# A graph layer on one core: tile 0's x loaded alone, its h made on VectorE, the first two chunks multiplied natively

### What is the reference?

```python
def _layernorm(x, axis=-1, eps=1e-05):
    m = jnp.mean(x, axis=axis, keepdims=True)
    v = jnp.var(x, axis=axis, keepdims=True)
    return (x - m) / jnp.sqrt(v + eps)

def _L0_gnn_ref(x, adj, W, b):
    neigh = adj @ x
    W_self = W[:, :F_IN]
    W_neigh = W[:, F_IN:]
    return x @ W_self.T + neigh @ W_neigh.T + b

h = jnp.maximum(_layernorm(x, axis=-1), 0.0)
x = x + _L0_gnn_ref(h, adj, L0_gnn_W, L0_gnn_b)
```

### What does the change do?

The first transfer is tile 0 of x alone, then half of chunk 0, then the other three tiles, then the rest of chunk 0. VectorE makes h of tile 0 by itself, from `(x - mean)`, cut at zero and scaled; the square root takes `eps` and the factor 4 inside ScalarE's activation, so `var_eps` is only computed for tile 0. Chunks 0 and 1 are both multiplied natively with that h, and there is no cast or low part for them. The twelve warming products on a zeroed `a_lo` become three native ones (512, 512 and 128 columns) on a constant of zeros that need no memset of the kernel's own. Tiles 0 to 3 are one part of `h_hi` and `h_lo`; statistics, inversions and relus of the early tiles move to other chunks. The scales and shifts are stored after chunk 123, and the first row is read back after chunk 127, four chunks later, where before both were together after chunk 122. Declarations of names and semaphores and a few lines that only repeat these changes are left out below.

```diff
--- before.py
+++ after.py
@@ -46,27 +46,28 @@
-X_AT = {2: 1, 8: 2, 16: 3} | {8 * g - 12: g for g in range(4, GROUPS)}
-GATHER = {8: (8, 10), 9: (10, 11), 10: (11, 12), 14: (12, 13), 16: (13, 14), 17: (14, 16)}
+X_AT = {2: 1, 8: 2, 17: 3} | {8 * g - 12: g for g in range(4, GROUPS)}
+GATHER = {8: (8, 11), 9: (11, 12), 16: (12, 13), 17: (13, 14), 18: (14, 16)}
 GATHER.update({2 * a - 12 + 2 * n: (a + n, a + n + 1) for a in range(4 * PER, TILES, PER) for n in range(PER)})
-EPS_AT = {2: 4, 3: 10, 4: 17} | {i: 2 * BATCHES[i][0] - 6 for i in range(5, len(BATCHES))}
-INVERT_AT = {2: 5, 3: 12, 4: 19} | {i: 2 * BATCHES[i][0] - 5 for i in range(5, len(BATCHES))}
-PARTS = [(0, 1), (1, 2), (2, 4)] + [(a, a + PER) for a in range(PER, TILES, PER)]
+INVERT_AT = {i: 2 * BATCHES[i][0] - 4 for i in range(3, len(BATCHES))}
+PARTS = [(a, a + PER) for a in range(0, TILES, PER)]
 AHEAD = 2 * PER
-NORMAL_AT = {t: 2 * a - 2 if t < a + PER // 2 else 2 * a - 1 for a, b in PARTS[3:] for t in range(a, b)}
-NORMS_AT = 122
+NORMAL_AT = {4: 2, 5: 4, 6: 6, 7: 7, 8: 13, 9: 14, 10: 14, 11: 15}
+NORMAL_AT.update({a + n: 2 * a - 2 + n // 2 for a in range(3 * PER, TILES, PER) for n in range(PER)})
+NORMS_AT = 123
+ROW_AT = 127
 CONSTS_AT = 60
-WHOLE = ((0, PER), (2, PER))
+WHOLE = 2
 HALVED = 17
...
-    return () if c == 0 else ((0, 2),) if c == 1 else ((0, 2), (2, 4)) if c < HALVED else ((0, 4),)
+    return () if c < WHOLE else ((0, 2), (2, 4)) if c < HALVED else ((0, 4),)
...
@@ -175,7 +179,7 @@
             def load_chunk(c):
-                if RAW <= c < RAW + len(WHOLE):
+                if RAW <= c < RAW + WHOLE:
@@ -194,8 +198,12 @@
-            load_x(0)
-            for c in range(CHUNKS):
+            half = PER // 2 * BANK
+            sp.dma_start(base[:, 0:1, :], x[:, 0:1, :]).then_inc(x_first, 16)
+            sp.dma_start(raw[:, 0, 0:half], adj[0, :, 0:half]).then_inc(half_loaded, 16)
+            sp.dma_start(base[:, 1:PER, :], x[:, 1:PER, :]).then_inc(x_loaded[0], 16)
+            sp.dma_start(raw[:, 0, half:CHUNK], adj[0, :, half:CHUNK]).then_inc(raw_loaded[0], 16)
+            for c in range(1, CHUNKS):
                 if c in X_AT:
@@ -207,6 +215,7 @@
                     sp.wait_ge(norm_ready, len(BATCHES))
                     for n, place in enumerate((rstd, shift)):
                         sp.dma_start(norms[n, :].rearrange("(p t) -> p t", p=P), place[:]).then_inc(norms_stored, 16)
+                if c == ROW_AT:
                     sp.wait_ge(norms_stored, 2 * 16)
                     load_row(0)
                 for q in range(GROUPS):
@@ -242,39 +251,34 @@
                 act.wait_ge(raw_loaded[c % RAW], loads(c))
-                if c >= HI:
+                if c >= WHOLE + HI:
                     act.wait_ge(chunk_used, c - HI + 1)
...
                 a, b = BATCHES[i]
-                act.wait_ge(var_ready, i + 1)
-                nc.scalar.activation(std[:, a:b], var_eps[:, a:b], ACT.Sqrt).then_inc(std_ready, 1)
+                act.wait_ge(mean_var_ready, b)
+                nc.scalar.activation(std[:, a:b], mean_var[:, a:b, 1], ACT.Sqrt, bias=four_eps[:], scale=4.0).then_inc(std_ready, 1)
...
-            def high_of(t):
-                act.wait_ge(norm_ready, t + 1)
-                normal(h_hi[:, t, :], t).then_inc(h_hi_ready, 1)
-            def full_of(t):
-                act.wait_ge(norm_ready, t + 1)
-                normal(h[:, t, :], t).then_inc(h_ready, 1)
-            def normalise(t, k):
+            def normalise(t):
+                k = t // PER
                 a, b = PARTS[k]
-                if t == a:
-                    act.wait_ge(norm_ready, 1 + [n for n, (first, last) in enumerate(BATCHES) if first <= a < last][0])
+                if t == max(a, 1):
+                    act.wait_ge(norm_ready, k + 2)
                     if b > AHEAD:
-                        act.wait_ge(h_lo_ready, sum(last <= b - AHEAD for _, last in PARTS))
+                        act.wait_ge(h_lo_ready, k - 1)
                 mm = normal(h[:, t % AHEAD, :], t)
...
                     mm.then_inc(h_ready, 1)
+                    act.wait_ge(first_ready, 1)
                     act.wait_ge(h_ready, k + 1)
-                    nc.scalar.copy(h_hi[:, a:b, :], h[:, a % AHEAD:a % AHEAD + b - a, :]).then_inc(h_hi_ready, 1)
+                    nc.scalar.copy(h_hi[:, a:b, :], h[:, a % AHEAD:a % AHEAD + PER, :]).then_inc(h_hi_ready, 1)
@@ -288,25 +292,21 @@
+            act.wait_ge(four_eps_ready, 1)
             root(0)
-            full_of(0)
-            high_of(0)
             root(1)
-            high_of(1)
-            full_of(1)
-            cast(1, 0, 2)
-            normalise(2, 2)
-            normalise(3, 2)
+            for t in range(1, PER):
+                normalise(t)
+            root(2)
             for c in range(2, CHUNKS):
...
                     cast(c, first, last)
-                for i in range(2, len(BATCHES)):
+                for i in range(3, len(BATCHES)):
                     if c == INVERT_AT[i]:
                         root(i)
-                for k, (a, b) in enumerate(PARTS):
-                    for t in range(a, b):
-                        if c == NORMAL_AT.get(t):
-                            normalise(t, k)
+                for t in range(PER, TILES):
+                    if c == NORMAL_AT[t]:
+                        normalise(t)
                 if c == 80:
@@ -323,16 +323,13 @@
...
         def _(dve):
-            nc.vector.memset(a_lo[:, 1, 0:BANK].bitcast(F32), 0.0).then_inc(zeros_ready, 1)
+            nc.vector.memset(four_eps[:], 4.0 * EPS).then_inc(four_eps_ready, 1)
...
                 dve.wait_ge(hi_ready, count(c, last))
-                if c == 1:
-                    dve.wait_ge(warmed, 1)
-                elif c >= LO:
+                if c >= WHOLE + LO:
                     dve.wait_ge(chunk_used, c - LO + 1)
@@ -346,25 +343,39 @@
-            def add_eps(i):
+            def normalise_first():
+                v, y, s, u = var_eps[:], guess[:, 0:1], scratch[:, 0:1], h[:, AHEAD - 1, :]
+                dve.wait_ge(mean_var_ready, 1)
+                nc.vector.tensor_scalar(v, mean_var[:, 0:1, 1], EPS, 4.0, ALU.add, ALU.mult).then_inc(first_step, 1)
+                nc.vector.tensor_scalar(u, base[:, 0, :], mean_var[:, 0, 0:1], 0.0, ALU.subtract, ALU.max).then_inc(first_step, 1)
+                dve.wait_ge(std_ready, 1)
+                nc.vector.reciprocal(y, std[:, 0:1]).then_inc(first_step, 1)
+                dve.wait_ge(first_step, 3)
+                nc.vector.scalar_tensor_tensor(out=s, in0=v, scalar=y, in1=y, op0=ALU.mult, op1=ALU.mult).then_inc(first_step, 1)
+                dve.wait_ge(first_step, 4)
+                nc.vector.scalar_tensor_tensor(out=rstd[:, 0:1], in0=s, scalar=3.0, in1=y, op0=ALU.subtract,
+                                               op1=ALU.mult, reverse0=True).then_inc(first_step, 1)
+                dve.wait_ge(first_step, 5)
+                nc.vector.tensor_scalar(h[:, 0, :], u, rstd[:, 0:1], None, ALU.mult).then_inc(first_ready, 1)
+                nc.vector.scalar_tensor_tensor(out=shift[:, 0:1], in0=mean_var[:, 0:1, 0], scalar=-1.0,
+                                               in1=rstd[:, 0:1], op0=ALU.mult, op1=ALU.mult).then_inc(norm_ready, 1)
+            def invert(i):
                 a, b = BATCHES[i]
-                dve.wait_ge(mean_var_ready, b)
-                nc.vector.tensor_scalar(var_eps[:, a:b], mean_var[:, a:b, 1], EPS, 4.0, ALU.add, ALU.mult).then_inc(var_ready, 1)
-            def invert(i):
-                a, b = BATCHES[i]
-                v, y, s = var_eps[:, a:b], guess[:, a:b], scratch[:, a:b]
+                y, s = guess[:, a:b], scratch[:, a:b]
                 dve.wait_ge(std_ready, i + 1)
                 nc.vector.reciprocal(y, std[:, a:b]).then_inc(newton_step, 1)
-                dve.wait_ge(newton_step, 4 * i + 1)
-                nc.vector.tensor_tensor(s, v, y, ALU.mult).then_inc(newton_step, 1)
-                dve.wait_ge(newton_step, 4 * i + 2)
-                nc.vector.tensor_tensor(s, s, y, ALU.mult).then_inc(newton_step, 1)
-                dve.wait_ge(newton_step, 4 * i + 3)
+                dve.wait_ge(newton_step, 4 * i - 3)
+                nc.vector.scalar_tensor_tensor(out=s, in0=mean_var[:, a:b, 1], scalar=EPS, in1=y, op0=ALU.add,
+                                               op1=ALU.mult).then_inc(newton_step, 1)
+                dve.wait_ge(newton_step, 4 * i - 2)
+                nc.vector.scalar_tensor_tensor(out=s, in0=s, scalar=4.0, in1=y, op0=ALU.mult, op1=ALU.mult).then_inc(newton_step, 1)
+                dve.wait_ge(newton_step, 4 * i - 1)
                 nc.vector.scalar_tensor_tensor(out=rstd[:, a:b], in0=s, scalar=3.0, in1=y, op0=ALU.subtract,
                                                op1=ALU.mult, reverse0=True).then_inc(newton_step, 1)
-                dve.wait_ge(newton_step, 4 * i + 4)
+                dve.wait_ge(newton_step, 4 * i)
```

(80 more changed lines are left out.)

### Where does the old version spend its time?

The page is one execution under the profiler, slowest core; times in us unless marked ns, Lnnn a source line. Parts: engine busy times, 40 slices in busy tenths (PEclk is TensorE's granted clock), DMA queues, the critical chain, the costliest instruction groups (busy, mean ns, idle before and its releaser), DMA issues.

```text
span 730.2 us, 8421 instructions
## 1 busy us (share of the span) xinstructions
PE 725.9 (99%) x3178; PEld 597.8 (82%) x3178; DVE 675.5 (93%) x600; ACT 542.5 (74%) x404; POOL 56.9 (8%) x35
## 2 busy tenths in 40 slices
PE   9999999999999999999999999999999999999998
PEld 6888888888888888888888888888888888888886
DVE  6999999999999999998999999999999999999995
ACT  6888878788877888877777676677666766677763
POOL 0000000000000000001010220112202122012200
PEclk9999999999999999999999999999999999999999
DMA  9999999999999999997999999999999999999991
GB/s 370 420 418 422 420 419 401 394 393 410 384 416 402 393 399 384 400 402 313 422 418 395 403 386 387 379 392 392 383 383 385 396 364 404 380 389 386 386 388 63
DMA packets 43784, 281.83 MB, mean 386 GB/s; under 512 B 5376, under 2 KB 5888, under 8 KB 10976
## 3 DMA queue, kind: packets, MB, share of 16 engines
q1 hardware_dynamic: 42544, 277.37, 95.9%
q0 software_dynamic: 1200, 3.93, 1.3%
HBM read 277.02 MB, written 4.26 MB: 385 GB/s over the span
## 4 chain that ended last, share of the span: by engine, by line
PE 98%; DVE 1%; issue 1%; DVEq 0%
PE bank L489 31%; PE bank L477 31%; PE bank L481 31%; PE bank L525 1%; PE bank L468 1%; DVE a_lo L337 1%; PE bank L519 0%; PE bank L502 0%; PE bank L518 0%; PE bank L501 0%; PE bank L517 0%; PE bank L500 0%; DVE strip_sb L458 0%; DVE base L396 0%; DVE base L391 0%
## 5 line engine op out<-in xcount | busy, mean ns | idle before, releaser
L337 DVE TENSOR_TENSOR a_lo<-raw,a_hi 128x2048 fp32r<-128x2048 f32 (+1 forms) x270 | 587.8, 2190 | 38.7 <-PE bank L489 33.0
L247 ACT CAST a_hi<-raw 128x2048 fp32r<-128x2048 f32 (+1 forms) x270 | 488.8, 1816 | 159.6 <-PE bank L489 132.7
L477 PE MATMUL bank<-a_hi,h_hi 128*128 128x512 f32 x1018 | 275.1, 389 | 0.0
L481 PE MATMUL bank<-a_hi,h_lo 128*128 128x512 f32 x1018 | 274.6, 389 | 0.0
L489 PE MATMUL bank<-a_lo,h_hi 128*128 128x512 f32 x1018 | 272.9, 390 | 0.1
L489 PEld LDWEIGHTS bank<-a_lo,h_hi 128*128 128x128 f32 x1018 | 190.9, 188 | 40.9 <-DVE a_lo L337 1.0
L477 PEld LDWEIGHTS bank<-a_hi,h_hi 128*128 128x128 f32 x1018 | 191.1, 188 | 40.1 <-issue 0.5
L481 PEld LDWEIGHTS bank<-a_hi,h_lo 128*128 128x128 f32 x1018 | 191.1, 188 | 39.8
L231 POOL PARTITION_BROADCAST base<-base x16 | 48.2, 3013 | 447.2 <-DMA base<-norms 335.9
L255 ACT ACTIVATE h<-base,shift,rstd 128x128 f32<-128x128 f32 x64 | 28.1, 485 | 1.0 <-DVE shift L368 1.0
L238 POOL DMA_DIRECT2D out<-strip_sb x15 | 8.5, 566 | 199.6 <-DVE strip_sb L409 199.6
(11 more groups left out here) (42 smaller groups left out, 104.9 us busy)
## 6 DMA issues: line engine op xcount, KB each, us to landing
raw<-adj_in SPq DMA_DIRECT2D x256, 1024.0 KB, 7.3
base<-x_in SPq DMA_DIRECT2D x16, 256.0 KB, 7.7
strip_sb<-x_t_in SPq DMA_DIRECT2D x16, 256.0 KB, 7.1
out<-strip_sb POOLq DMA_DIRECT2D x15, 256.0 KB, 7.0
base<-norms SPq DMA_DIRECT2D x16, 4.0 KB
out<-strip_sb SPq DMA_DIRECT2D x2, 128.0 KB, 1.7
w<-w_t_in SPq DMA_DIRECT2D x2, 64.0 KB, 6.4
norms<-rstd SPq DMA_DIRECT2D x1, 32.0 KB, 5.9
```

Source lines behind the costliest of these rows:

```text
L247: nc.scalar.copy(a_hi[:, c % HI, part], raw[:, c % RAW, part]).then_inc(hi_ready, 1)
L337: nc.vector.tensor_tensor(a_lo[:, c % LO, part], raw[:, c % RAW, part], a_hi[:, c % HI, part].bitcast(F32), ALU.subtract).then_inc(lo_read ...
L477: nc.tensor.matmul(bank[:], h_hi[:, tile, :], a_hi[:, c % HI, n * BANK:(n + 1) * BANK], start=start, stop=False)
L481: nc.tensor.matmul(bank[:], h_lo[:, tile, :], a_hi[:, c % HI, n * BANK:(n + 1) * BANK], start=False, stop=False)
```

### How long did it take before?

| | us |
|---|---|
| median of 3 runs | 732.89 |
| lowest, highest | 732.79, 733.45 |
| profiled execution, its own time | 732.2 |
| its span in the profile | 730.2 |

### What was predicted before the run?

TensorE was taken to bound the kernel, so only a shift of its start counts: chunk 3 beginning at 15.8 us instead of 16.44 gains 0.65 us, kept to the end, giving 732.2 us, range 731.5 to 733.3.

### What happened to the run time?

Run time stayed within half a per cent, up by 0.16%.

| | before | after |
|---|---|---|
| median, us | 732.79 (17 runs, 731.87 to 733.45) | 733.9 (17 runs, 733.28 to 735.22) |
| profiled execution: its span, us | 730.2 | 732.2 |

The ratio after to before is 1.0016, interval 1.0008 to 1.0023: 1.1 us slower. The two profiled spans differ by 2.0 us; single executions of one kernel scatter by over 1 us, so the size comes from the medians and the profiles are read for the mechanism.

What follows compares the result with a forecast made beforehand.

Steps and rivals of the forecast that it cites:

- within 0.2% of before: Whole kernel's time: within 0.2% of before had chance 0.75, faster by over 0.2% 0.14, slower 0.11.
- The bytes ahead of it in the queue are the same: Front loads: chunk 2 has the same bytes queued ahead, so its cast still starts at 11.84 us when it lands.
- the 1.2 us that I counted from the warming's end: Start of TensorE: warming held it until 6.93 us; chunk 0 could begin at 5.7 or sooner, winning at least 1.2.
- The bound at chunk 2: Chunk 2's cast at 11.84 us, VectorE's subtractions until 15.34, last low products 0.45: chunk 3 begins at 15.8, not 16.44.
- the 6.9 that I had summed: Native chunks 0 and 1 on TensorE: 3.44 us each, 6.9 us together, done by 12.6 us at the latest.
- my 0.65: Start of chunk 3: the gain is 0.65 us, whatever more the earlier start wins.
- TensorE is saturated and keeps the gain: Steady stretch behind chunk 3's start: TensorE is saturated and keeps the 0.65 us gain.
- The later moves touch engines on which TensorE does not wait: Later chunks: moved gathers, norms stores and row 4 chunks later touch engines on which TensorE does not wait; no size given.
- The rival that I gave for slower: Start: clock low through chunk 0, which costs 6.9 us; chunk 2 begins at 16.0, time 735.2 us; slower had chance 0.11.

### Why was the prediction wrong?

The forecast was 732.2 us, 0.6 us faster than before; the measured median is 733.9, 1.1 us slower (ratio 1.0016, interval 1.0008 to 1.0023). That is still within 0.2% of before, as I had called likeliest, but on the other side and above my range of 731.5 to 733.3.

**The main cause: loading chunk 0 in two halves makes the first transfers slow, and all behind them late.** The kernel before with nothing changed but chunk 0 loaded in two column halves took 734.91 us against 732.68 (1.0028, 1.0016 to 1.0040). With all four front transfers of the change (tile 0 of x, half of chunk 0, the other tiles, the other half) and none of its other edits, it took 734.5 us (1.0024). The changed kernel with these loads put back whole took 732.78 us, the time of before (1.0002, 0.9993 to 1.0012). In the changed kernel chunk 2 is there and its cast starts at 14.36 us instead of 11.84, TensorE waits for data 2.8 us in all in front of chunks 0 and 1, and chunk 3 begins at 18.57 us instead of 16.44.

**The step that failed** was, of chunk 2, "The bytes ahead of it in the queue are the same", from which I took its landing unchanged. The bytes were the same and the time they took was not: from 2 to 6 us the queue moved 177 and 196 GB/s instead of 332 and 430, with its engines 76 to 85% busy. The 4096 B packets of the halves took 276 to 387 ns between 3 and 5 us, 159 ns where undisturbed. The Trainium skill's page "DMA: Bandwidth & Descriptors", section "Specifications", gives 512 B as the least transfer for line rate. The trace agrees for undisturbed packets (4096 B in 159 ns is 25.8 B/ns, 8192 B in 309 ns is 26.5), but not in the first 6 us of the kernels with halves, where packets of eight times that size ran at about half the rate. Sending x in two transfers, with packets of 512 and 1536 B, moved chunk 2 by only 0.5 us and gave a ratio of 1.0005 (0.9995 to 1.0015), so small packets of x are not the main cost. Why the halves are slow stays open. Slow packets near the start aren't peculiar to the halves: 8192 B took 545 ns in the kernel before between 2.5 and 3.0 us, and 621 ns with x in two transfers between 3.0 and 3.5. But there it is over half a microsecond later (319 and 323 ns), and with the halves it lasts to about 6 us. The number of transfers alone doesn't make the difference, for x in two transfers adds one as the halves do. A half reads 4096 B of every 8192 B in memory, but since the second half's packets run at 168 ns after 6.5 us in the changed kernel, that pattern alone doesn't explain it either.

**The start wasn't h's to set.** The prediction let chunk 0 begin at 5.7 us or sooner because h of tile 0 would be there. Chunk 0 itself lands at 6.14 us when loaded whole, and in the changed kernel its first half alone lands no earlier (issued at 1.18, 5.0 us to landing; its products begin at 6.27). Of the 1.2 us that I counted from the warming's end (6.93), at most 0.8 were there. And 6.93 belongs to the one profile that I read: the same twelve warming products took 5.49 and 5.47 us in two profiles and 4.51 and 4.47 us in two others, in which they end at 5.96 us at the latest, before the 6.14. The activation table is now loaded behind ScalarE's wait, on tile 0's path (3.16 to 4.44 us), where before it was loaded at 0.72; I hadn't seen that. Bringing it back to 0.72 gave h at 4.50 and one time of 734.0, so it cost nothing while data was late. With the loads whole it does hold up chunk 0, which then begins at 6.60 us, against 6.28 with the table early.

**The bound at chunk 2 is there, but it isn't what made my number come out.** I had said that chunk 3 can't begin earlier than 4.0 us behind the start of chunk 2's cast (11.84 to 15.8), however early chunk 0 begins. In the changed kernel this is the path: cast at 14.36, chunk 3 at 18.57, 4.2 us later. With the loads whole and the table early the kernel took 732.33 us (0.9997, 0.9987 to 1.0006), near my 732.2, and chunk 2's cast started at 11.83. But there TensorE was not held by VectorE: chunk 0 began at 6.28 us, the native chunks took 7.11 us instead of the 6.9 that I had summed, chunk 2 began at 13.38, and the chain of waits stays on TensorE from there to chunk 3 at 16.14. That is 0.3 us ahead of before instead of my 0.65, and the interval includes no gain at all, so the near match is partly luck.

**"TensorE is saturated and keeps the gain" was half wrong.** Take the changed kernel with its loads whole, once with the late table load and once with the early one. The second was 2.07 us ahead at chunk 3 and only 1.0 us at the end. It lost the rest between 42 and 71 us, where its weight loads waited 1.6 us for VectorE and those of the first one not at all. A lead at the start is partly given back where TensorE catches up with VectorE and with the transfers that VectorE releases.

**"The later moves touch engines on which TensorE does not wait" wasn't quite so.** In the profile of the changed kernel TensorE waits 0.3 us for a low part from VectorE between 60 and 100 us, right behind statistics and an inversion that VectorE makes between two subtractions. In the profile of before TensorE doesn't wait at all between 24 and 100 us. Which of the moves does it wasn't tried; with the loads put back and all these moves in place the kernel took the time of before within the intervals (1.0002 and 0.9997), so no cost of them shows in the medians.

**The rival that I gave for slower (a clock that stays low) is real, but it isn't this loss.** In the profile of the changed kernel the native records (two for each product of 512 columns) start 0.43 us apart within each block, the full pace, and TensorE idles between blocks. With only the table load moved early the changed kernel was caught at the slow pace, sixteen records in 9.06 us, and still began chunk 2 at 15.08 us, no later than the 15.55 of the fast profile, since the late data leaves room for it. With the loads whole, one profile shows the records 0.85 us apart until about 10 us (sixteen in 8.86 us), another 0.43 apart almost from the start (7.11 us). There a late clock costs TensorE up to 1.75 us at the start (8.86 less 7.11), but the medians of these two kernels don't differ from that of before by more than their intervals (1.0002 and 0.9997).

### What carries over to other kernels?

Equal bytes in a queue don't take equal time: when a front load is cut so that the first work can start sooner, look at when the last transfer of the start lands, for that is what the streaming stretch hangs on. Read the landing time of the first data before counting on an earlier start: here it came after h, with or without the change. And a lead won at the start of a pipeline is worth only what its next slowest engine, here VectorE, lets through.

### What did the runs show of the hardware?

- The 1 MB chunk in two halves of 128 rows x 4096 B, issued right behind 256 KB of x at the start, landed at 9.2 us; in one transfer of 8192 B rows at 6.2 us, with the same 256 KB of x ahead of it.
- In one transfer of 8192 B rows only the first packets are slow: 545 ns on average between 2.5 and 3.0 us in the kernel before, 309 to 319 ns from 3.0 us on.
- The time at which TensorE's clock goes from 1.2 to 2.4 GHz moves. With the three warming products on constants records were 0.43 us apart from about 4 us on in one profile, from somewhere between 4.5 and 6.3 in another, and from about 10 in two; before that they (or the warming products) were 0.85 apart. In each, TensorE had worked from 0.77 us to 4.50 or 4.95 and then idled for 1 to 2 us. The twelve warming products of the kernel before, which follow each other without a pause from 1.44 us on, went from 0.43 to 0.23 us apart between 4.6 and 4.9 us in two profiles and stayed 0.43 apart to the last one, begun at 6.3 us, in two others. The granted clock's column says 1.00 throughout, so here the level is read from the pace of the records. The Trainium skill's page "TensorE: Matmul & The Clock Gate", section "Part 1: The HAM clock gate (the "warmup" mystery)", calls the number of slow products at the start run-variable. These traces agree as far as they go, in different kernels with the same three warming products: no native record at the slow pace in two of them, the first four or five in the other two.
- The activation table load (1.28 us) stood at 0.72 us when the first activation was ScalarE's first instruction with one wait, and behind the wait, at 3.16, when another wait stood ahead of it. One early activation with the same function moved it back to 0.72.
